# Nyström attention's inverse: the product for P and the square of S issued together over four quadrants of TensorE

## The edit

The new P of iteration k-1 and the square of S of iteration k are issued as one interleaved group of 16 products. The square stays in its quadrants (low to low, high to high), and the new P uses the two others: a head's S and D in the low half give a P in the high half, and the other way round. Y follows: its first step reads low and writes high, the middle ones work in the crossed halves, and the last step, whose P has crossed as well, brings Y back. The number of products is the same. The square now waits for `d_done` and `y_done` of the iteration before, which only the product for P waited for.

```diff
             pe.wait_ge(s["own_exp"], 1)
             landmark_scores(3, 1)
 
-            def heads_product(to, left, right, signal):
+            def crossed(hd):
+                return half(hd + 1)
+
+            def heads_product(to, left, right, signal, to_half=half, from_half=half):
 
                 for hd in range(HEADS):
-                    r, p = half(hd), hd // 2
-                    mm = pe.matmul(to[r, cols(p, M)], left[r, p, :], right(r, p), start=True, stop=True)
+                    r, p = from_half(hd), hd // 2
+                    mm = pe.matmul(to[to_half(hd), cols(p, M)], left[r, p, :], right(r, p), start=True, stop=True)
                 mm.then_inc(s[signal], 1)
 
             def keys_scores(p, k):
...
             def iteration(k):
                 S, D = pS[k % 2], pD[k % 2]
                 pe.wait_ge(s["s_done"], k)
-                heads_product(bank[0][:, 0:PM], S, lambda r, p: S[r, p, :], "s2_mm")
-                if k > 1:
-                    new_p(k - 1)
+                if k == 1:
+                    heads_product(bank[0][:, 0:PM], S, lambda r, p: S[r, p, :], "s2_mm")
+                else:
+                    square_and_new_p(k)
                 fill(k, 0)
                 pe.wait_ge(s["d_done"], k)
                 if k < ITERS - 1:
...
                 step_y(k - 1)
                 fill(k, 1)
 
-            def new_p(k):
-
+            def square_and_new_p(k):
+
+                S, last_s, last_d = pS[k % 2], pS[(k - 1) % 2], pD[(k - 1) % 2]
+                pe.wait_ge(s["d_done"], k - 1)
+                pe.wait_ge(s["y_done"], k - 1)
+                for p in range(PAIRS):
+                    low, high = half(0), half(1)
+                    pe.matmul(bank[0][low, cols(p, M)], S[low, p, :], S[low, p, :], start=True, stop=True)
+                    pe.matmul(bank[2][low, cols(p, M)], last_s[high, p, :], last_d[high, p, :], start=True, stop=True)
+                    new = pe.matmul(bank[2][high, cols(p, M)], last_s[low, p, :], last_d[low, p, :], start=True, stop=True)
+                    square = pe.matmul(bank[0][high, cols(p, M)], S[high, p, :], S[high, p, :], start=True, stop=True)
+                new.then_inc(s["pn_mm"], 1)
+                square.then_inc(s["s2_mm"], 1)
+
+            def last_new_p(k):
                 pe.wait_ge(s["d_done"], k)
                 pe.wait_ge(s["y_done"], k)
-                heads_product(bank[2][:, 0:PM], pS[k % 2], lambda r, p: pD[k % 2][r, p, :], "pn_mm")
+                heads_product(bank[2][:, 0:PM], pS[k % 2], lambda r, p: pD[k % 2][r, p, :], "pn_mm", crossed)
 
             def step_y(k):
                 pe.wait_ge(s["p_done"], k + 1)
...
                     pe.wait_ge(s["y_done"], k)
                 else:
                     pe.wait_ge(s["y0_done"], 1)
-                heads_product(bank[2][:, 0:PM], pP, lambda r, p: pY[k % 2][r, p, :], "y_mm")
+                at = half if k == 0 else crossed
+                heads_product(bank[2][:, 0:PM], pP, lambda r, p: pY[k % 2][r, p, :], "y_mm",
+                              half if k == ITERS - 1 else crossed, at)
 
 
             def values_projected(part):
...
 
             for k in range(1, ITERS):
                 iteration(k)
-            new_p(ITERS - 1)
+            last_new_p(ITERS - 1)
             fill(ITERS - 1, 2)
             step_y(ITERS - 1)
             pe.wait_ge(s["a1t_evac"], 1)
```

## What the kernel has to compute

```python
def moore_penrose_pinv(x, iters=6):             # x: 8 heads of 64 x 64 on each core
    z = swapaxes(x, -1, -2) / (max(abs(x).sum(-1)) * max(abs(x).sum(-2)))
    for _ in range(iters):
        xz = x @ z
        z = 0.25 * z @ (13 * I - xz @ (15 * I - xz @ (7 * I - xz)))
    return z

h = token_layer(x, W, b)                        # (8, 371, 128)
h = h + attention(layernorm(h))                 # softmaxes, attn1 @ pinv(attn2) @ (attn3 @ v), convolution
h = h + position_layer(layernorm(h))            # einsum('btn,btd,nde->bte'), N = D = 128
```

## Baseline

| what | value |
|---|---|
| three timed executions | 155.88, 172.87, 173.32 us |
| the profiled execution | 155.91 us, its span 154.1 us |
| spans of the 8 cores | 152.9 to 154.1 us, TensorE's granted clock 0.998 to 1.000 |
| TensorE matmuls, VectorE, ScalarE busy | 96%, 80%, 77% of the span |
| iterations 1 to 5 begin on TensorE (square of S) | 50.72, 54.65, 58.76, 63.65, 69.05 us |
| last product with Y, `uw` begins | 75.39 us |
| TensorE's idle time from 50 to 79 us, as far as the profile shows waits | two waits of 0.2 us |
| 8 matmul instructions of twice the width, 128x128, alone on the array (L507, in the chain) | 0.88 us |
| iteration 5: the product that steps Y begins | 71.19 us |

### Its profile

The page is one execution under the profiler, slowest core; times in us unless marked ns, Lnnn a source line. Parts: engine busy times, 40 slices in busy tenths (PEclk is TensorE's granted clock), DMA queues, the critical chain, the costliest instruction groups (busy, mean ns, idle before and its releaser), DMA issues.

```text
span 154.1 us, 3738 instructions; the slowest of 8 cores (152.9 to 154.1 us)
## 1 busy us (share of the span) xinstructions
PE 147.6 (96%) x1252; PEld 111.8 (73%) x1252; DVE 123.0 (80%) x409; ACT 118.0 (77%) x361; POOL 75.3 (49%) x87
## 2 busy tenths in 40 slices
PE   7998998999999999999999999999999999999992
PEld 3356974767666775998897687877877887777881
DVE  0078997798998966657558899998999888999891
ACT  3266986768689678787579999888887978887870
POOL 5005930047001020023800079999699985988970
PEclk9999999999999999999999999999999999999999
DMA  4998799999999999940299990000000000000000
GB/s 96 238 313 275 221 325 317 315 340 344 336 225 217 213 213 213 217 102 2 28 181 211 219 189 0 0 2 2 4 0 0 0 17 0 2 0 6 0 17 16
DMA packets 4238, 20.87 MB, mean 135 GB/s; under 512 B 469, under 2 KB 1576, under 8 KB 2040
## 3 DMA queue, kind: packets, MB, share of 16 engines
q0 software_dynamic: 2304, 16.78, 43.9%
q1 hardware_dynamic: 1765, 3.75, 8.9%
q10 hardware_dynamic: 150, 0.10, 0.2%
HBM read 20.44 MB, written 0.19 MB: 134 GB/s over the span
## 4 chain that ended last, share of the span: by engine, by line
PE 77%; DVE 8%; ACT 6%; DMA 4%; issue 2%; SPq 1%; DVEq 0%
PE bank L683 13%; PE bank L685 13%; PE bank L684 13%; PE bank L455 8%; PE bank L400 5%; DMA win<-win_in 4%; PE bank L341 3%; PE bank L312 3%; PE bank L464 2%; PE bank L507 2%; PE bank L391 2%; PE bank L459 1%; DVE big_a L1185 1%; PE bank L629 1%; PE bank L518 1%
## 5 line engine op out<-in xcount | busy, mean ns | idle before, releaser
L1139 POOL TENSOR_TENSOR acc<-acc,zring 126x512 f32<-126x512 f32 (+1 forms) x41 | 53.8, 1327 | 18.0 <-ACT zring L1034 15.8
L1034 ACT ACTIVATE zring<-bank,fa 126x128 f32<-126x128 f32 (+1 forms) x168 | 47.6, 399 | 8.4 <-PE bank L685 8.2
L1514 DVE SCALAR_TENSOR_TENSOR acc<-bank,fa,acc 126x128 f32<-126x128 f32 (+1 forms) x182 | 49.3, 338 | 2.8 <-PE bank L685 2.6
L683 PE MATMUL bank<-v_hi,xhi 128*126 128x512 f32 (+1 forms) x95 | 38.2, 402 | 0.2 <-DVE acc L1511 0.2
L685 PE MATMUL bank<-v_hi,xlo 128*126 128x512 f32 (+1 forms) x95 | 37.5, 395 | 0.0
L684 PE MATMUL bank<-v_lo,xhi 128*126 128x512 f32 (+1 forms) x95 | 37.4, 394 | 0.0
L683 PEld LDWEIGHTS bank<-v_hi,xhi 128*126 128x126 f32 (+1 forms) x95 | 17.6, 186 | 4.9 <-issue 0.9
L685 PEld LDWEIGHTS bank<-v_hi,xlo 128*126 128x126 f32 (+1 forms) x95 | 17.6, 185 | 4.5
L684 PEld LDWEIGHTS bank<-v_lo,xhi 128*126 128x126 f32 (+1 forms) x95 | 17.6, 185 | 4.1
L1099 POOL DMA_DIRECT2D v_lo<-vw x8 | 7.1, 1046 | 17.6 <-ACT v_lo L842 17.6
L842 ACT ACTIVATE v_lo<-v_hi 128x512 fp32r<-128x512 f32 x22 | 12.9, 625 | 0.0
(11 more groups left out here) (226 smaller groups left out, 266.6 us busy)
## 6 DMA issues: line engine op xcount, KB each, us to landing
v_hi<-vw POOLq DMA_DIRECT2D x8, 1024.0 KB, 18.6
v_lo<-vw POOLq DMA_DIRECT2D x8, 1024.0 KB, 16.4
pack_c<-pack_c_in SPq DMA_DIRECT2D x1, 1152.0 KB, 11.0
win<-win_in SPq DMA_DIRECT2D x3, 324.6 KB, 7.0
wqkt<-wqkt_in SPq DMA_DIRECT2D x1, 512.0 KB, 8.6
win<-win_in SPq DMA_DIRECT2D x2, 162.3 KB, 4.1
rows<-rows_in SPq DMA_DIRECT2D x1, 192.0 KB, 13.1
pack_b<-pack_b_in SPq DMA_DIRECT2D x1, 190.5 KB, 8.9
```

The source lines that it names most:

```text
L683: pe.matmul(to[W[i], :], xhi[:, i, W[i]], v_hi[:, cols(c, GRP), :], start=True, stop=False)
L1034: ins = act.activation(to, product_bank(i, c)[W[i], cols(j)], ACT.Copy, scale=fa[W[i], i, GRP * c + j:GRP * c + j + 1])
L1139: pool.tensor_tensor(to, to, zring[W[i], n % ZR, :], ALU.add).then_inc(s["accp"], 1)
L1514: dve.scalar_tensor_tensor(to, prod, w, to, ALU.mult, ALU.add).then_inc(s["acc_step"], 1)
```

## Timing with the edit

About level: a run takes 0.4% less time than it did.

The changed kernel took 155.64 us against 156.27 us before (medians of 10 executions each); the ratio is 0.996 with a 95% interval of 0.9949 to 0.997, so between 0.5 and 0.8 us were saved where 1.1 had been forecast.

The account below looks back on a forecast made before the run. TensorE, busy almost without a gap, bounds the inverse. Savings of 0.25 + 0.40 + 0.43 + 0.1, about 1.2 us less something for handovers, gave 154.8 us against 155.9, with 154.1 to 156.0 holding it 8 times in 10.

Parts of the forecast that it names:

- The joined group at about 0.65 us: Inverse, iterations 2 to 5: square and product for P as one group take about 0.65 us, 0.43 less than before.
- The slack of D as the bound on what is kept: The product waiting for D moves up only by its slack; kept: 0.25, 0.40, 0.43 us in iterations 2, 3, 4.
- The sum of 1.2 us: Savings in iterations 2 to 5 of the inverse: 0.25 + 0.40 + 0.43 + 0.1, about 1.2 us, something off for handovers.
- Iteration 5, 0.1 us: In iteration 5, P is ready at 71.03 and the Y product began at 71.19, leaving only about 0.1 us.
- Nothing lost behind the joined groups: The position layer behind the inverse, bound by TensorE, starts earlier by the same amount, about 1.2 us.
- The way to the other side: Quadrants sharing columns take turns: pair stays 1.08 us, square ends about 0.5 us later, time about 156.7 us; no chance given.

## Review

### Why the prediction was right about the overlap and wrong in its sum

**The main cause.** The kernel is faster because the square and the product for P keep four quadrants of TensorE at work instead of two: the pair takes 0.63 us instead of 1.08, in iterations 2 to 5, in a stage where TensorE had almost no idle time. It is faster by only 0.4% (ratio 0.996, 0.9949 to 0.997) because the joined group has to wait for Y before the square too, and that costs 0.39 us in iteration 2; another 0.19 us is lost behind the joined groups. With only ScalarE's order changed so that Y is ready in time, the ratio to the kernel before is 0.9924 (0.9889 to 0.996), where the change as it is gave 0.9959 (0.9936 to 0.9983) on the same chip. With only the wait put ahead of the square in the kernel before, the stage (from the square of iteration 1 to the first instruction on u_tok) grows from 27.64 to 27.95 us.

About half of what the four quadrants give comes without interleaving, from the other quadrants alone. From the square of iteration 1 to the product that steps Y in iteration 5 the kernel before takes 20.48 us, with the crossed products one after the other 19.92, and with the joined groups and no wait for Y 19.34 (medians over the cores, added up).

**The joined group at about 0.65 us: right.** It measured 0.63.

**The slack of D as the bound on what is kept: right for iterations 2 to 4.** D can't come earlier, so the product that waits for it can move up only until it meets D. The forecast was 0.25, 0.40 and 0.43 us; the distances from square 2 to 3, 3 to 4 and 4 to 5 fell by 0.23, 0.38 and 0.45. In iterations 2 and 3, where D limits, TensorE now starts the product 0.05 to 0.06 us behind D's end.

**The sum of 1.2 us: wrong, since a term was missing.** The prediction counted what the joining removes and what D holds back. It had no term for the wait on Y that moves ahead of the square, though the diff shows the wait and the trace before shows its price: the copy of Y ended at 54.82 us, the square had begun at 54.65. The distance from the first to the second square grew from 3.93 to 4.25 us. It is 3.86 once the wait is taken away, by letting the group write another bank or by an earlier copy of Y. So the wait costs 0.39 us, and the remaining 0.07 is gained in iteration 1, where the first Y step is crossed and its first matmuls start among the last of the product before it.

**Iteration 5, 0.1 us: wrong, it gave nothing.** The prediction saw that P's readiness limits the product that steps Y there, but took the square to end when it did. That product came 2.15 us behind the square before, 2.14 after. In the profiled executions P was ready 1.98 us behind the square's start before and 2.04 after, as ScalarE's copy of the square began 0.79 us behind it and not 0.73. With square and crossed P one after the other there, the product came at 2.08. So the interleaved square ends about 0.06 us later, and that takes back what P's earlier start would give.

**Nothing lost behind the joined groups: wrong by 0.19 us.** From that Y product to the end of the inverse's use (the first instruction on u_tok) it took 7.16 us before and 7.35 after. With only the wait moved in the kernel before it is 7.16 on all cores. Of the 0.19, 0.07 goes with the crossing: no core of any run with crossed products is under 7.22, and all eight have 7.22 to 7.24 where the group writes another bank. The rest is TensorE starting the last product for P late behind the end of the copy of Y: 0.29 to 0.35 us on seven of eight cores after, 0.14 or 0.15 on six of eight before. The crossing alone doesn't make it late: two cores of the kernel before are at 0.24 and 0.34, and with crossed products and another bank all eight are at 0.14 or 0.15. The weights are loaded 0.10 to 0.12 us behind the copy's end on every core either way. Why the matmul then starts late was not settled.

**The account.** Overlap and crossing gave 0.07 + 0.22 + 0.38 + 0.45 + 0.01 = 1.13 us up to the Y product of iteration 5 (the distances with the wait gone, against before); the wait took 0.39 and the end 0.19. That leaves 0.55, and the stage was 0.57 shorter. So about half of the gain was lost in two places that the sum had left out. That the gain itself, 1.13, comes within 0.05 us of the 1.18 forecast is in part luck: 0.07 of it, from the first Y step, was in no term, and it made up for most of the 0.1 that iteration 5 didn't give.

**The way to the other side**, quadrants that share columns taking turns, didn't occur: such a group would have taken 1.08 us.

### What to carry to other kernels

When two groups of work are merged into one, the group starts when the latest of all their inputs is there: take every wait that moves forward, and compare in the trace the time at which its signal came with the time at which the first group began. A signal that comes 0.2 us after that start, as the copy of Y did here, was free before and isn't any more. If such a wait appears, look at what the engine that sends the signal did just before; work that nobody waits for can often go behind the copy that somebody needs.

### What the runs showed of the hardware

- Groups of 64x64 products in other quadrants than the group before them overlap with it without being interleaved. With the square in one pair of quadrants and P in the other, one after the other in the program, the two took 0.91 us instead of 1.08; finely interleaved, 0.63. This placement, with the Y steps moved along with it and the order of the program unchanged, gave a ratio of 0.9968 (0.9954 to 0.9982).
- Four quadrants at once issued 32 matmul instructions of 64 columns in 0.63 us, about 20 ns each, with the first ones and the handover in it; two quadrants took 34 ns each.
- TensorE sometimes pauses inside a group with nothing to wait for: between two matmuls of one joined group that are normally some 10 ns apart lay 0.49 us. In the run with the other bank it cost three of eight cores 0.35 to 0.50 us, with Y moved up two of eight 0.08 and 0.24, and none of the 24 cores of the three other profiled executions with a joined group in iteration 3. All five pauses come after the 23rd of the group's 32 matmul instructions.
- Those pauses go with a late packet of an instruction queue (q8 on the pages, 10 packets of 16 KB, this one 0.9 us long). On the five cores the last packet before the group of iteration 3 began 1.50 to 2.02 us ahead of the group's first matmul, on the 35 others 2.13 to 2.74 us ahead; the matmuls went on 2.24 to 2.48 us after the packet's start. This fits TensorE running out of instructions, but no run moved that packet by itself.
